# Two layers of sparse graph attention: fourteen primary slots, three own spill blocks and one block shared by eight tiles

**Profile.** How to read it: one execution, slowest core, us unless ns; L and a number is a source line. 1 busy time by engine, 2 the same in 40 slices (tenths; PEclk the granted TensorE clock), 3 DMA queues, 4 the chain that set the end, 5 groups by cost and what they waited for, 6 DMA issues and landing times.

```text
span 2979.3 us, 38308 instructions
## 1 busy us (share of the span) xinstructions
PE 1635.7 (55%) x8964; PEld 1386.2 (47%) x9026; DVE 1743.1 (59%) x9833; ACT 1063.5 (36%) x2439; POOL 2191.3 (74%) x2313
## 2 busy tenths in 40 slices
PE   4767667666667767767635444444444444444443
PEld 2555555555555545555524334433433444343343
DVE  5877777777777777777534444344444434434443
ACT  4766666666666666666310010000001000000000
POOL 4777777777777777777657777777777777777774
PEclk7878778878878877887756666666666666666666
DMA  8766666766766766675222222222222222222221
GB/s 313 257 240 256 244 229 254 257 227 246 260 234 235 258 246 227 253 259 200 51 45 57 56 57 56 57 56 57 57 57 57 57 56 56 58 56 57 58 56 39
DMA packets 120472, 435.66 MB, mean 146 GB/s; under 512 B 42048, under 2 KB 66880, under 8 KB 103744
## 3 DMA queue, kind: packets, MB, share of 16 engines
q1 hardware_dynamic: 46656, 281.37, 24.3%
q0 software_dynamic: 73728, 153.50, 21.4%
HBM read 426.18 MB, written 8.52 MB: 146 GB/s over the span
## 4 chain that ended last, share of the span: by engine, by line
POOL 39%; issue 19%; DVE 16%; DMA 14%; PE 10%; ACT 1%; DVEq 0%; POOLq 0%; SPq 0%; ACTq 0%
POOL keys L546 27%; DMA keys<-in_L_gnn_ks_dram,idx 11%; POOL keys L518 9%; PE ps_y L1278 5%; DVE prod L918 3%; POOL keys L525 3%; DMA keys<-wh_rows,idx 2%; DVE cols L791 2%; DVE found L793 2%; DMA adj_sb<-in_adj_dram 1%; DVE cand L783 1%; PE ps_score L1231 1%; DVE keys L1104 1%; PE ps_spill L1245 1%; DVE cand L793 1%
## 5 line engine op out<-in xcount | busy, mean ns | idle before, releaser
L546 POOL DMA_INDIRECT keys<-wh_rows,idx x1152 | 1095.9, 951 | 374.7 <-issue 344.1
L518 POOL DMA_INDIRECT keys<-in_L_gnn_ks_dram,idx x960 | 913.0, 951 | 327.3 <-issue 282.5
L1278 PE MATMUL ps_y<-keys,ident 128*128 128x128 f32 x1920 | 369.5, 380 | 343.1 <-DVE keys L1121 343.1
L1278 PEld LDWEIGHTS ps_y<-keys,ident 128*128 128x128 f32 x1920 | 357.5, 291 | 358.8 <-DVE keys L1121 186.4
L564 ACT ACTIVATE hit<-adj_sb 128x8192 bf16<-128x8192 int32 x63 | 442.3, 7021 | 27.4 <-DMA adj_sb<-in_adj_dram 27.4
L1079 DVE TENSOR_TENSOR spread<-slot_hot,keys 128x100 f32<-128x100 f32 x192 | 39.1, 258 | 620.5 <-DMA keys<-wh_rows,idx 620.5
L1231 PE MATMUL ps_score<-spread,to_row 128*128 128x25 f32 (+1 forms) x768 | 150.1, 345 | 372.4 <-DVE spread L1079 345.8
L1231 PEld LDWEIGHTS ps_score<-spread,to_row 128*128 128x128 f32 x768 | 128.3, 248 | 418.4 <-DVE spread L1079 361.1
L1278 PEld LDWEIGHTS ps_y<-weighed,ident 128*128 128x128 f32 x1890 | 314.6, 263 | 3.7 <-ACT weighed L634 3.7
L1278 PE MATMUL ps_y<-weighed,ident 128*128 128x128 f32 x1890 | 313.8, 344 | 3.4 <-ACT weighed L634 3.4
L629 ACT ACTIVATE weighed<-keys,prob 128x128 f32<-128x128 f32 x960 | 293.1, 390 | 3.5
(11 more groups left out here) (152 smaller groups left out, 3082.0 us busy)
## 6 DMA issues: line engine op xcount, KB each, us to landing
adj_sb<-in_adj_dram SPq DMA_DIRECT2D x126, 2048.0 KB
keys<-in_L_gnn_ks_dram,idx POOLq DMA_INDIRECT x1152, 2.6
keys<-wh_rows,idx POOLq DMA_INDIRECT x1152
wh_rows<-wh_sb SPq DMA_DIRECT2D x64, 66.0 KB
adj_sb<-in_adj_dram SPq DMA_DIRECT2D x4, 1024.0 KB, 9.0
x_sb<-in_x_dram SPq DMA_DIRECT2D x64, 64.0 KB
out_dram<-x SPq DMA_DIRECT2D x64, 64.0 KB, 1.6
weighed<-in_L_gnn_a_dram SPq DMA_DIRECT2D x1, 128.0 KB, 4.4
```

Of the source, the lines that this page charges most:

```text
L518: pool.indirect_dma_start(out=keys[:, b, s, 0:D], out_offset=None, in_=ks, in_offset=bass.IndirectOffsetOnAxis(ap=idx[:, b, s:s + 1], axis ...
L546: pool.indirect_dma_start(out=keys[:, b, s, :], out_offset=None, in_=wh_dram, in_offset=bass.IndirectOffsetOnAxis(ap=idx[:, b, s:s + 1], a ...
L1278: mm(ps_y[:, 0:D], ident[:, :], rows[:, s, 0:D], start=(s == 0), stop=False)
```

**Timings so far.**

- median of 3 runs: 2980.36 us (2980.09 to 2981.82)
- profiled execution, its own time: 2981.18 us
- span of that execution: 2979.3 us
- GpSimd (POOL) busy: 2191.3 us, 74%
- VectorE (DVE) busy: 1743.1 us, 59%
- TensorE (PE) busy: 1635.7 us, 55%
- ScalarE (ACT) busy: 1063.5 us, 36%
- first gather of layer 1 begins: 1505.82 us

**Reference program.**

```python
def attention0(q, k, adj):                       # layer 0
    s = leaky_relu(q @ k.T, 0.2)
    return softmax(where(adj > 0, s, -9e15), axis=1) @ k

def attention1(h, adj, W, a):                    # layer 1: 4 heads of 32
    Wh = (h @ W).reshape(N, 4, 32)
    e = leaky_relu(src(Wh)[:, None] + dst(Wh)[None], 0.2)
    p = softmax(where(adj > 0, e, -9e15), axis=1)
    return elu(einsum('ijh,jhd->ihd', p, Wh).reshape(N, 128))

x = layernorm(x + attention0(x, L0_gnn_ks, adj))
x = layernorm(x + attention1(x, adj, W, a))
```

**Patch.** A tile has 14 primary slots, three spill blocks of its own and one place in a fourth block that eight consecutive tiles share. A running offset (`base_all`) places each tile's overflow behind that of the tile before it. In layer 0 each tile still gathers the fourth block for itself. In layer 1 the eight tiles' index lists of that block are added to one list, gathered once per eight tiles; there each tile's spill blocks are gathered ahead of its primary slots, scores are formed in two parts, and the sum of the last tile starts on half of its slots. The first eight entries of the sorted list are taken over directly and only 32 are selected again. GpSimd's loops and DVE's second loop are unrolled, indices are read from `idx_all` in place, and ScalarE's copies of indices are gone.

```diff
-PRIMARY = 15
+PRIMARY = 14
-BLOCKS = 3
+OWN = 3
+BLOCKS = OWN + 1
+SHARE = 8
+KEEP = 8
+EXTRA = 8
...
             def gather(t, half, b):
...
-            tiles_of(pool, gather, 2)
+            for t in range(TILES):
+                gather(t, t // 2, t % 2)
...
                 def gather2(t, half, b):
-                    pool.wait_ge(T["idx_copied"], t + 1)
...
-                    for s in range(GATHERS):
+                    if t % SHARE == 0:
+                        g = t // SHARE
+                        pool.indirect_dma_start(
+                            out=shared_keys[:, g % 2, :], out_offset=None, in_=wh_dram,
+                            in_offset=bass.IndirectOffsetOnAxis(ap=shared_idx[:, g:g + 1], axis=0)
+                        ).then_inc(shared_in[g % 2], 16)
+                    for s in range(PRIMARY, PRIMARY + OWN):
...
+                    for s in range(PRIMARY):
...
-                    largest(cols[:, b, 0:SLOTS], found[:, :])
+                    largest(cols[:, b, KEEP:SLOTS], found[:, :])
...
             def spill_map(t, half, b):
                 dve.wait_ge(end_ready, t + 1)
-                mark(nc.vector.tensor_copy(spill_end[:, b, :], ps_end[:, 0:2]))
-                link(nc.vector.tensor_copy(at(end_all, t), ps_end[:, 0:2]))
-                make_map(b).then_inc(map_ready, 1)
+                mark(nc.vector.tensor_copy(cols[:, b, SLOTS:SLOTS + 1], ps_end[:, 0:1]))
+                mark(nc.vector.tensor_copy(end_all[:, t, 0:2], ps_end[:, 0:2]))
+                link(nc.vector.tensor_scalar(end_all[:, t, 2:4], ps_end[:, 0:2], float(OWN * P), base_all[:, t:t + 1],
+                                             ALU.max, ALU.add))
+                mark(nc.vector.tensor_tensor(shift[:, b, OWN:BLOCKS], row_iota[:, OWN:BLOCKS], base_all[:, t:t + 1],
+                                             ALU.subtract))
+                if (t + 1) % SHARE:
+                    link(nc.vector.tensor_scalar(over[:, :], ps_end[:, 2:3], float(OWN * P), float(-OWN * P), ALU.max,
+                                                 ALU.add))
+                    mark(nc.vector.tensor_tensor(base_all[:, t + 1:t + 2], base_all[:, t:t + 1], over[:, :], ALU.add))
+                make_map(t, b).then_inc(map_ready, 1)
...
+            link(nc.vector.tensor_copy(bad[:, 3, :], idx_all[:, :, GATHERS - 1]))
+            link(nc.vector.tensor_reduce(shared_sum[:, 0, :], bad[:, 3, :].rearrange("p (g t) -> p g t", t=SHARE), AX, ALU.add))
+            nc.vector.tensor_copy(shared_idx[:, :], shared_sum[:, 0, :]).then_inc(shared_idx_ready, 1)
...
                     if attend:
-                        scores2a(*prev)
+                        scores2_spill(*prev)
+                        if maps:
+                            scores2_primary(*prev)
                     if end:
                         norm2_a(t - 2, half - 1, b)
                     if attend:
-                        scores2b(*prev)
+                        scores2_back(*prev)
+                        if maps:
+                            maxima2(*prev)
                     if end:
                         norm2_b(t - 2, half - 1, b)
                     if attend:
+                        if not maps:
+                            scores2_primary(*prev)
+                            maxima2(*prev)
                         weigh2(*prev)
...
+                def last_sum2(b):
+                    pe.wait_ge(last_weighed, 1)
+                    for s in range(PART):
+                        mm(ps_y[:, 0:D], ident[:, :], keys[:, b, s, 0:D], start=(s == 0), stop=False)
+                    pe.wait_ge(last_weighed, 2)
+                    for s in range(PART, PRIMARY):
+                        mm(ps_y[:, 0:D], ident[:, :], keys[:, b, s, 0:D], start=False, stop=False)
+                    pe.wait_ge(T["weighted"], TILES)
+                    sum_spill2(b)
```

More of the change, by code:

```diff
@@ L94, in adj_resnorm_kernel @@
         grid_cols = sb("grid_cols", [P, FOLD, MULTI], I32)
[L95 to L99, removed]
+        grid_found = sb("grid_found", [P, FOLD * MULTI])
+        found = sb("found", [P, SLOTS - KEEP + EXTRA])
+        cols = sb("cols", [P, 2, SLOTS + 1])
         spill_n = sb("spill_n", [P, 1])
         spill_gt = sb("spill_gt", [P, SPILL])
-        below_end = sb("below_end", [P, BLOCKS * P])
+        below_end = sb("below_end", [P, BLOCKS * P], BF16)
         to_spill = sb("to_spill", [P, 2, BLOCKS * P])
@@ L134, in adj_resnorm_kernel @@
         slot_all = sb("slot_all", [P, TILES, BLOCKS])
-        end_all = sb("end_all", [P, TILES, 2])
+        end_all = sb("end_all", [P, TILES, 4])
+        base_all = sb("base_all", [P, TILES])
+        over = sb("over", [P, 1])
+        shift = sb("shift", [P, 2, BLOCKS])
+        shared_sum = sb("shared_sum", [P, 2, TILES // SHARE])
+        shared_idx = sb("shared_idx", [P, TILES // SHARE], U32)
         src_all = sb("src_all", [P, TILES, H])
@@ L147, in adj_resnorm_kernel @@
         ident = sb("ident", [P, P])
-        upper = sb("upper", [P, 2, P])
-        ones = sb("ones", [P, SPILL])
+        upper = sb("upper", [P, 3, P])
+        ones = upper[:, 2, 0:SPILL]
         eps_sb = sb("eps_sb", [P, 1])
@@ L172, in adj_resnorm_kernel @@
         ps_code = [bank("ps_code0"), bank("ps_code1")]
-        ps_end = ps_spill[:, 0:2]
+        ps_end = ps_spill[:, 0:3]
+        ps_back2 = ps_spill[:, 0:H * SPILL]
         ps_pick = ps_spill[:, 64:64 + BLOCKS * (SPILL + 1)].rearrange("p (c s) -> p c s", c=BLOCKS)
         ps_back = ps_score[:, :]
-        ps_pf = ps_score[:, 128:128 + BLOCKS * H * SPILL]
+        ps_back1 = ps_score[:, 512 - SPILL:512]
+        ps_pf = ps_score[:, 0:BLOCKS * H * SPILL]
+        ps_prob_spill = ps_xs[:, 320:320 + 2 * BLOCKS * H].rearrange("p (b c h) -> p b c h", b=2, c=BLOCKS)
         ps_prob = ps_xs[:, 0:2 * H * SLOTS].rearrange("p (b h s) -> p b h s", b=2, h=H)
@@ L196, in adj_resnorm_kernel @@
          wh_copied, x1_kept) = (S[n] for n in names)
-        T = {n: sem("second_" + n) for n in ("end_copied map_ready mapT_ready mapT_copied spread_ready back_ready e_ready "
+        T = {n: sem("second_" + n) for n in ("map_ready mapT_ready mapT_copied spread_ready back_ready e_ready "
                                              "prob_ready prob_spread pf_ready weighted y_ready low_ready exp_ready "
-                                             "var_ready rstd_ready out_ready idx_copied").split()}
+                                             "var_ready rstd_ready out_ready").split()}
         gathered2 = [sem("second_gathered0"), sem("second_gathered1")]
+        spill_gathered2 = [sem("second_spill_gathered0"), sem("second_spill_gathered1")]
+        last_weighed = sem("last_weighed")
+        shared_in = [sem("shared_in0"), sem("shared_in1")]
+        shared_idx_ready = sem("shared_idx_ready")
         out_stored = [sem("out_stored0"), sem("out_stored1")]
@@ L509, in gather @@
                 pool.wait_ge(idx_ready, t + 1)
-                if not isinstance(t, int) or t >= 2:
+                if t >= 2:
                     pool.wait_ge(scored, t - 1)
@@ L514, in gather @@
                 for s in range(PRIMARY):
-                    if s == PART and (not isinstance(t, int) or t >= 2):
+                    if s == PART and t >= 2:
                         pool.wait_ge(weighted, t - 1)
@@ L526, in gather @@
                         out=keys[:, b, s, 0:D], out_offset=None, in_=ks,
-                        in_offset=bass.IndirectOffsetOnAxis(ap=idx[:, b, s:s + 1], axis=0)
+                        in_offset=bass.IndirectOffsetOnAxis(ap=idx_all[:, t, s:s + 1], axis=0)
                     ).then_inc(spill_gathered[b], 16)
-            gather(0, 0, 0)
-            gather(1, 0, 1)
-            tiles_of(pool, gather, 2)
+            for t in range(TILES):
+                gather(t, t // 2, t % 2)
             with pool.If(sparse(pool) == 0):
@@ L540, in gather2 @@
                 def gather2(t, half, b):
-                    pool.wait_ge(T["idx_copied"], t + 1)
-                    if not isinstance(t, int) or t >= 2:
+                    if t >= 2:
                         pool.wait_ge(T["y_ready"], t - 1)
                     pool.sem_inc(settled, 1)
-                    for s in range(GATHERS):
+                    if t % SHARE == 0:
[5 more added lines that the diff above has]
+                    for s in range(PRIMARY, PRIMARY + OWN):
                         pool.indirect_dma_start(
                             out=keys[:, b, s, :], out_offset=None, in_=wh_dram,
[L548 to L552, removed]
+                            in_offset=bass.IndirectOffsetOnAxis(ap=idx_all[:, t, s:s + 1], axis=0)
+                        ).then_inc(spill_gathered2[b], 16)
+                    for s in range(PRIMARY):
+                        pool.indirect_dma_start(
+                            out=keys[:, b, s, :], out_offset=None, in_=wh_dram,
```

(112 more changed lines are left out.)

55 lines of the change are left out of this document (20 added, 35 removed).

**Forecast.** GpSimd's issue of gathers was taken to bound layer 1, with DVE and TensorE finishing each tile beside it. Sum: 2980 - 70 (fewer gathers) - 8 (end) + 1 (between the layers) = 2903 us, range 2892 to 2922.

**Effect.** New time over old: 0.9777, so faster.

The changed kernel takes 2915.19 us (median of 4 runs, 2913.27 to 2915.57) against 2980.61 us before (4 runs, 2980.09 to 2981.82). The ratio is 0.9777, with a 95% interval of 0.9765 to 0.979: 65.4 us, or 2.2%, faster. The forecast was 2903 us, between 2892 and 2922.

The account below looks back on a forecast made before the run.

Parts of the forecast that it names:

- 56 x 1.25 = 70 us: Layer 1: 1096 gathers in place of 1152, GpSimd setting the pace, save 70 us, taken as whole.
- The wait for the sum of the tile two before: Layer 1: a tile's gathers wait for this sum; 1.7 us of slack covers tiles 1.1 us shorter.
- The end: Layer 1's last tile, rows' first use to sum read: about 10 us in place of 18, 8 us saved.
- 1.25 us a gather: GpSimd in layer 1: busy plus issue time of each gather, 1440 us for 1152, whatever the gather carries.
- no change in layer 0: Layer 0 keeps 18 gathers and 22.5 us a tile; 4 us of slack between list and gather.
- 1 us more between the layers: Stretch between layer 0 and layer 1: 1 us added to the sum.
- the way to slower that the forecast named: Layer-0 loop outgrows its 4 us slack by 1.5 us a tile: 96 us, ending about 2999; slower in all 0.04.

**Why the prediction was right, but for the length of a gather.**

**What carried the gain.** The forecast said that GpSimd's gathers set the pace in layer 1, that 56 fewer of them save 56 x 1.25 = 70 us, and that this is the gain. It is: with only the sharing undone, so that layer 1 issued 1152 gathers again and kept everything else, the kernel took 2987.35 us against 2915.19, 72.2 us more and 0.2% more than before the change. The stretch of layer 1's gathers went from 1446.6 to 1383.8 us.

**The wait for the sum of the tile two before.** The forecast said that the slack of this wait, 1.7 us, covers a tile that is 1.1 us shorter, and that gathering the spill blocks first helps besides. The 1.7 us was the last tile's; the tightest tile of layer 1 had 1.4 us from the sum's end to its first gather. With the old order of the gathers put back, that time fell to 0.8 us in about ten tiles, and there GpSimd waited, with up to 0.9 us ahead of a gather in place of 0.3. So the slack alone did not cover every tile; with the spill blocks first it was at least 2.5 us and GpSimd never waited. It was a small matter: with the old order the gathers' stretch kept its length (1381.7 us) and the kernel took 2918.9 us. The order guards the gain and does not make it.

**The end.** The forecast was 8 us saved behind the last gather, and 8.9 were measured: the last tile needs 10.4 us from the first use of its rows to its sum where it needed 18.0. The spill part done ahead carries most of it: with the primary slots gathered first again this end was 5.3 us longer. What the last sum begun on half of the slots adds was not run alone.

**The step that was mis-sized.** The forecast took 1.25 us a gather as fixed, "whatever the gather carries", and missed 7 us in layer 1: 62.8 us came of 70. What a gather carries did not lengthen it (an undisturbed one takes 0.94 us in either layer); what DVE does at its start did. In layer 1, 35 gathers took 1.2 us in place of 0.94, and 32 of these began 0.22 us behind the start of the operation that builds the map of spilled places. This operation reads two tensors from SBUF. In the changed kernel it starts at that point of GpSimd's beat in half of the tiles; what put it there (it was split in two for the shared block, and a tile's timing is new) no run shows. With one of the two tensors read from PSUM in layer 1 instead, at the same point of the beat and with the same length, the gathers were back at 0.94 us, their stretch took 1374.5 us, which is 72.1 less than before the change, and the kernel took 2907.5 us. With the other tensor moved to PSUM, which also made the operation start 0.2 us later, it took 2906.2 us. With the operation pushed 0.2 us back and its operands as they were, it took 2914.6 us, as the next operation with two SBUF inputs then held the gathers up. The trace before the change had 7 gathers of over 1.12 us in layer 1, each behind another product of two tensors in SBUF, that of the spilled rows with their weights; the prediction did not look at the spread of the durations, only at their mean.

The Trainium skill says of this, in "SBUF — State Buffer", section "Who interferes with whom", that a DVE instruction with two SBUF inputs contends with a GpSimd instruction that reads SBUF, through an interface that both share. The trace agrees: 1.21 us against 0.94, gone with one input in PSUM.

**Layer 0 and the stretch between.** The forecast said no change in layer 0, by 4 us of slack, and 1 us more between the layers. The slack held (its median went from 4.05 to 5.2 us), so the way to slower that the forecast named, a layer-0 loop longer than its slack, did not come. Yet layer 0's gathers took 4.4 us more, with 18 gathers of 1.2 us behind the same map operation where there were none before: 18 x 0.27 = 4.9 us. That this operation is the cause there too is read from the trace; no run moves its operands in layer 0, where the kernel has all eight banks of PSUM in use. Between the layers it was 2.3 us, not 1: three new operations that build the shared list (0.7 us on the chain), and four blocks in place of three in the steps behind the last gather (1.7 us on it).

Missed in all: about 7 us in layer 1, 4 in layer 0 and 1 between, of which the earlier first gather and the end gave back 2; all of it stays inside the range of 2892 to 2922 us.

**What to carry to other kernels.**

Where an engine issues without a pause, count its instructions: what is taken from the count is the gain, and the slack of every wait that guards it, in the tightest round and not in one picked out, has to be larger than what a round gets shorter. Look at the spread of the durations as well as at their mean; a second cluster of lengths points to another engine's instruction at that moment. If gathers on GpSimd set the pace, read one operand of large DVE operations from PSUM where a bank is free, rather than move them in time.

**What the runs showed of the hardware.**

A DVE operation with both inputs in SBUF, started 0.22 us ahead of an indirect gather, makes the gather 0.27 us longer (1.21 us against 0.94). The length of the delay is set by the end of the DVE operation. In the kernel before, the product of the spilled rows (L1121, both inputs in SBUF) lengthened the eight gathers of layer 1 that started 0.05 to 0.33 us behind it; these are two of them in its timeline:

```profile
1789.59 0.56 DVE L1121 TENSOR_TENSOR keys<-keys,prob_spill 128x384 f32<-128x384 f32 x1
1789.64 1.32 POOL L546 DMA_INDIRECT keys<-wh_rows,idx  x1 [0.30 <-issue]
...
2942.34 0.56 DVE L1121 TENSOR_TENSOR keys<-keys,prob_spill 128x384 f32<-128x384 f32 x1
2942.67 1.05 POOL L546 DMA_INDIRECT keys<-wh_rows,idx  x1 [0.30 <-issue]
```

The first gather starts 0.05 us behind the operation and takes 1.32 us, the second 0.33 us behind it and takes 1.05; both end 0.81 or 0.82 us after the operation does, as all eight do, and as the 32 of the changed kernel do behind the first part of the map operation. The change moved one operand of this product to PSUM (L1161 there): with the primary slots gathered first, 12 gathers started 0.04 to 0.25 us behind it, and all took 0.94 or 0.95 us.

Two tensors in SBUF are not the only case. The operation ahead of the map reads one tensor from SBUF and one number for each row, and writes to SBUF; in the kernel before, five gathers of layer 1 started 0.13 to 0.24 us behind it and took 0.98 to 1.10 us, each ending 0.81 or 0.82 us after it. One of them:

```profile
1971.78 0.41 DVE L870 TENSOR_SCALAR below_end<-pos_iota,cols 128x384 f32<-128x384 f32 x1
1971.90 1.10 POOL L546 DMA_INDIRECT keys<-wh_rows,idx  x1 [0.30 <-issue]
```

It also goes the other way round: in the kernel before, a map operation that started 0.08 us ahead of a gather took 0.68 us in place of 0.62, and the gather kept its 0.94.

```profile
2018.39 0.68 DVE L871 SCALAR_TENSOR_TENSOR to_spill<-pos_iota,cols,below_end 128x384 f32<-128x384 f32 x1
2018.47 0.94 POOL L546 DMA_INDIRECT keys<-wh_rows,idx  x1 [0.30 <-issue]
```

The beat of the two engines locks: in half of the tiles of layer 1 the map operation started 1.02 or 1.03 us behind the start of a gather, so a collision of 0.27 us recurs in tile after tile and does not average out. How many of them layer 0 has differs between executions whose layer 0 is the same: in the six profiles with it there are 18 to 37 of about 1.2 us, and layer 0's gathers take 1452.4 to 1458.2 us. That may be part of the 6 us between the fastest and the slowest of the runs with the sharing undone, of which one was profiled.
